# Splitting the hidden activations of a fused FFN into three bf16 parts instead of two fp32r parts

## The diff under test

h is kept as three bf16 parts instead of two fp32r parts. VectorE computes rest = h - high, in f32, ScalarE rounds rest to the middle part, and VectorE computes low = rest - middle. The down product multiplies all three parts, by the bf16 ternary weight as it was prepared; the cast of it to fp32r goes away. Between the operations on a block the order is h, rest, low on VectorE and relu, high, middle on ScalarE, each one block later than the one before it.

```diff
--- before.py
+++ after.py
@@ -15,7 +15,6 @@
 
 F32 = mybir.dt.float32
 BF16 = mybir.dt.bfloat16
-F32R = mybir.dt.float32r
 ACT = mybir.ActivationFunctionType
 AX = mybir.AxisListType
 
@@ -968,7 +967,7 @@
 
 
 
-SP_ = 2
+SP_ = 3
 HR = 4
 
 
@@ -983,13 +982,13 @@
         norm = Norm(c, s)
         r = s.sb("relu", [P, HR, GN])
         h = s.sb("h", [P, HR, GN])
-        hs = s.sb("hs", [P, 2, HB, SP_, GN], F32R)
-        w2r = s.sb("w2r", [P, HB, D], F32R)
+        rest = s.sb("rest", [P, HR, GN])
+        hs = s.sb("hs", [P, 2, HB, SP_, GN], BF16)
         ys = s.sb("ys", [P, 2, 2 * D])
         hp = s.ps("hp", [P, 4, GN])
         yp = s.ps("yp", [P, GT, D])
         h_filled, relu_ready, h_ready, hi_ready = s.sem("h_filled"), s.sem("relu_ready"), s.sem("h_ready"), s.sem("hi_ready")
-        lo_ready, w2r_ready = s.sem("lo_ready"), s.sem("w2r_ready")
+        rest_ready, mid_ready, lo_ready = s.sem("rest_ready"), s.sem("mid_ready"), s.sem("lo_ready")
         y_ready, ys_ready, y_used = s.sem("y_ready"), s.sem("ys_ready"), s.sem("y_used")
 
         def pairs(engine, body):
@@ -1022,7 +1021,7 @@
                             pe.wait_ge(ys_ready, g * 2 - 1 + j // 2)
                         for b in range(HB):
                             for a in range(SP_):
-                                mm = pe.matmul(yp[:, j, :], hs[:, v, b, a, j * P:(j + 1) * P], w2r[:, b, :],
+                                mm = pe.matmul(yp[:, j, :], hs[:, v, b, a, j * P:(j + 1) * P], w2T[:, b, :],
                                                start=(b == 0 and a == 0), stop=(b == HB - 1 and a == SP_ - 1))
                         if j % 2 == 1:
                             mm.then_inc(y_ready, 1)
@@ -1032,7 +1031,6 @@
                 norm.transposes(pe, 1)
                 up(1)
                 norm.transposes(pe, 2)
-                pe.wait_ge(w2r_ready, 1)
                 down(0, 0)
                 up(2)
                 with pe.Fori(1, G // 2 - 1) as m:
@@ -1051,14 +1049,13 @@
             @block.gpsimd
             def _(pool):
                 norm.pool_prologue(pool)
-                pool.tensor_copy(w2r[:, :, :], w2T[:, :, :]).then_inc(w2r_ready, 1)
                 with pool.Fori(1, G) as g:
                     norm.power(pool, g)
 
             @block.scalar
             def _(act):
                 def split(g, v):
-                    for b in range(HB + 1):
+                    for b in range(HB + 2):
                         if b < HB:
                             act.wait_ge(h_filled, g * HB + b + 1)
                             if not (isinstance(g, int) and g == 0 and b < HR):
@@ -1071,6 +1068,9 @@
                             act.copy(hs[:, v, b - 1, 0, :], h[:, (b - 1) % HR, :]).then_inc(hi_ready, 1)
                         if b == HB and not (isinstance(g, int) and g == G - 1):
                             norm.copy_out(act, g + 1, h_filled, g * HB + HB)
+                        if b >= 2:
+                            act.wait_ge(rest_ready, g * HB + b - 1)
+                            act.copy(hs[:, v, b - 2, 1, :], rest[:, (b - 2) % HR, :]).then_inc(mid_ready, 1)
 
                 norm.copy_out(act, 0)
 
@@ -1082,18 +1082,24 @@
             @block.vector
             def _(dve):
                 def split(g, v):
-                    for b in range(HB + 1):
+                    for b in range(HB + 2):
                         if b < HB:
                             dve.wait_ge(relu_ready, g * HB + b + 1)
                             if not (isinstance(g, int) and g == 0 and b < HR):
                                 dve.wait_ge(hi_ready, g * HB + b - HR + 1)
-                                dve.wait_ge(lo_ready, g * HB + b - HR + 1)
+                                dve.wait_ge(rest_ready, g * HB + b - HR + 1)
                             dve.tensor_tensor(h[:, b % HR, :], hp[:, b % 4, :], r[:, b % HR, :], ALU.mult).then_inc(h_ready, 1)
-                        if b >= 1:
+                        if 1 <= b < HB + 1:
                             dve.wait_ge(hi_ready, g * HB + b)
-                            if b == 1 and not (isinstance(g, int) and g < 2):
+                            if not (isinstance(g, int) and g == 0 and b <= HR):
+                                dve.wait_ge(lo_ready, g * HB + b - HR)
+                            dve.tensor_tensor(rest[:, (b - 1) % HR, :], h[:, (b - 1) % HR, :], hs[:, v, b - 1, 0, :],
+                                              ALU.subtract).then_inc(rest_ready, 1)
+                        if b >= 2:
+                            dve.wait_ge(mid_ready, g * HB + b - 1)
+                            if b == 2 and not (isinstance(g, int) and g < 2):
                                 dve.wait_ge(y_ready, g * 2 - 2)
-                            dve.tensor_tensor(hs[:, v, b - 1, 1, :], h[:, (b - 1) % HR, :], hs[:, v, b - 1, 0, :],
+                            dve.tensor_tensor(hs[:, v, b - 2, 2, :], rest[:, (b - 2) % HR, :], hs[:, v, b - 2, 1, :],
                                               ALU.subtract).then_inc(lo_ready, 1)
 
                 def add(g):
```

## What the kernel has to compute

```python
def _L0_ffn_ref(x, fast_b, w_fc, w_proj, u, v, gate):
    def _bitlinear(x, w_latent):
        scale = jnp.clip(jnp.mean(jnp.abs(w_latent), axis=1, keepdims=True), 1e-05, None)
        tern = jnp.clip(jnp.round(w_latent / scale), -1.0, 1.0)
        w = w_latent + (tern - w_latent)
        return x @ (w * scale).T
    h = _bitlinear(x, w_fc) + gate * (x @ v.T @ fast_b.T @ u.T)
    r = jnp.maximum(h, 0.0)
    return _bitlinear(r * r, w_proj)

x = x + mamba(x)
x = x + _L0_ffn_ref(_layernorm(x), ...)     # stage ffn1
x = x + attn(_layernorm(x))
x = x + _L0_ffn_ref(_layernorm(x), ...)     # stage ffn2
...
```

## Where the time went without the edit

| | |
|---|---|
| time, median of 3 runs | 3782.77 us (3779.09 to 3785.13) |
| profiled execution: time | 3779.09 us |
| profiled execution: span | 3777.4 us |
| PE busy | 3186.4 us (84%) |
| PEld busy | 1786.5 us (47%) |
| DVE busy | 2543.9 us (67%) |
| ACT busy | 1640.2 us (43%) |
| POOL busy | 1467.0 us (39%) |
| PE clock granted, in tenths, over 40 equal slices | 9999999999999889899898999997998998998997 |

### Its profile

How to read it: one execution, slowest core, us unless ns; L and a number is a source line. 1 busy time by engine, 2 the same in 40 slices (tenths; PEclk the granted TensorE clock), 3 DMA queues, 4 the chain that set the end, 5 groups by cost and what they waited for, 6 DMA issues and landing times. The chain is left out here.

```text
span 3777.4 us, 54026 instructions
## 1 busy us (share of the span) xinstructions
PE 3186.4 (84%) x15480; PEld 1786.5 (47%) x15481; DVE 2543.9 (67%) x4913; ACT 1640.2 (43%) x3271; POOL 1467.0 (39%) x1549
## 2 busy tenths in 40 slices
PE   7988898889679789798988999786896787998985
PEld 3333333333236543444344356554574476665564
DVE  6999899898976575684757666697245764223435
ACT  4756666666434256365555644112132232223122
POOL 4898889888820121213122100111653100001553
PEclk9999999999999889899898999997998998998997
DMA  4555545555510000000000000810243794000246
GB/s 133 143 135 136 128 137 139 126 137 133 137 36 0 16 2 2 2 2 2 2 2 1 2 1 1 226 33 2 99 146 119 185 131 60 12 16 0 72 132 209
DMA packets 357981, 283.02 MB, mean 75 GB/s; under 512 B 214026, under 2 KB 273982, under 8 KB 357728
## 3 DMA queue, kind: packets, MB, share of 16 engines
q1 hardware_dynamic: 344672, 246.43, 26.2%
q0 software_dynamic: 13056, 33.65, 2.6%
HBM read 205.69 MB, written 76.16 MB: 75 GB/s over the span
## 5 line engine op out<-in xcount | busy, mean ns | idle before, releaser
L678 POOL TENSOR_TENSOR mamba_dBu<-mamba_du,mamba_bcs 128x512 f32<-128x512 f32 x512 | 639.4, 1271 | 131.7 <-DMA mamba_bcs<-mamba_bc 92.7
L601 PE MATMUL mamba_banks<-mamba_hc,ident 128*128 128x512 f32 x1024 | 538.3, 634 | 148.2 <-DVE mamba_hc L918 148.2
L848 ACT ACTIVATE mamba_banks<-mamba_delta,mamba_a_neg 128x512 f32<-128x512 f32 x512 | 352.3, 690 | 183.9 <-DVE mamba_hc L918 172.7
L1610 DVE TENSOR_REDUCE attn_mp<-attn_banks 128x1 f32<-128x512 f32 (+3 forms) x768 | 383.5, 551 | 64.6 <-PE attn_banks L1318 43.6
L601 PEld LDWEIGHTS mamba_banks<-mamba_hc,ident 128*128 128x128 f32 x1024 | 180.6, 195 | 463.7 <-DVE mamba_hc L918 353.1
L911 DVE TENSOR_TENSOR_SCAN mamba_banks<-mamba_banks,mamba_dBu 128x512 f32<-128x512 f32 x256 | 312.2, 1220 | 60.9 <-ACT mamba_banks L848 36.2
L918 DVE TENSOR_TENSOR mamba_hc<-mamba_banks,mamba_bcs 128x512 f32<-128x512 f32 x512 | 344.0, 673 | 9.4 <-PE mamba_banks L601 9.4
L911 DVE TENSOR_TENSOR_SCAN mamba_banks<-mamba_banks,mamba_h_end,mamba_dBu 128x512 f32<-128x512 f32 x256 | 327.2, 1278 | 21.6 <-ACT mamba_banks L848 12.2
L1315 PE MATMUL attn_banks<-attn_kT,attn_qT 96*128 96x512 bf16 (+3 forms) x768 | 269.3, 370 | 12.8 <-ACT attn_kT L1499 5.3
L1330 PE MATMUL attn_banks<-attn_qT,attn_kT 98*128 98x512 bf16 (+3 forms) x768 | 243.8, 337 | 12.3 <-ACT attn_r L1518 4.8
L1013 PE MATMUL ffn_hp<-ffn_xT,ffn_w1T 128*128 128x512 f32 x512 | 230.6, 606 | 10.1 <-ACT ffn_xT L229 6.7
(11 more groups left out here) (397 smaller groups left out, 6490.3 us busy)
## 6 DMA issues: line engine op xcount, KB each, us to landing
mamba_bcs<-mamba_bc SPq DMA_DIRECT2D x256, 512.0 KB, 4.9
moe_slots_moe<-moe_pad SPq DMA_DIRECT2D x2, 9252.0 KB, 56.6
moe_xg<-moe_slots_moe SPq DMA_DIRECT2D x144, 128.5 KB, 2.1
mix_qkv<-mixA_qkv SPq DMA_DIRECT2D x8, 1536.0 KB, 5.9
mixA_y<-moe_rows SPq DMA_DIRECT2D x16, 512.0 KB, 5.8
mix_qk<-mix_qkv SPq DMA_DIRECT2D x16, 512.0 KB, 7.7
mix_v<-mix_qkv SPq DMA_DIRECT2D x16, 256.0 KB, 7.4
mix_out<-mixB_oh SPq DMA_DIRECT2D x16, 256.0 KB, 7.0
```

The costliest lines, as they stand in the source:

```text
L601: pe.matmul(banks[:, SUMS + k % PAIR, :], c.ident[:, :], hc[:, n % RING, :], start=False, stop=True, skip_group_check=True).then_inc(sem(" ...
L678: pool.tensor_tensor(dBu[:, n % RING, :], du[:, v, k, :], bcs[:, i_of(n) % 4, 0, :], ALU.mult)\
L848: act.activation(banks[:, n % RING, :], delta[:, v, k, :], ACT.Exp, scale=a_neg[:, k, st:st + 1])\
L1610: dve.tensor_reduce(mp[:, qt // GT, j, qt % GT, at // 512:at // 512 + 1], banks[:, item % SLOTS, 0:size], AX.X, ALU.max).then_inc(sem("rin ...
```

## Timing with the edit

Slower: a run takes 1.1% more time than it did.

| | before | after |
|---|---|---|
| time, median | 3782.79 us (3779.09 to 3785.13, 4 runs) | 3825.87 us (3816.81 to 3830.27, 4 runs) |
| ratio to before | | 1.0107, 95% interval 1.0089 to 1.0125 |
| span of the profiled execution | 3777.4 us | 3820.5 us |
| PE busy | 3186.4 us | 3225.9 us |
| DVE busy | 2543.9 us | 2617.6 us |

The kernel became slower by 43 us, 1.1%. The first view is the busy time of each engine in one period of ffn1, from one down product to the next, first in the kernel after, then in the kernel before; it answers to the earlier trace rows.

A forecast was written before the change was run, and what follows sets the result against it. The prediction took TensorE to bound the two ffn stages and summed 3783 + 43 for the down products + 3 for the stage starts = 3829 us, between 3814 and 3846, with a chance of 0.95 for slower.

The forecast's parts named there:

- TensorE sets the pace in the FFN stages: In both ffn stages TensorE was taken to set the pace, busy 29.66 of 30 us at granted clock 1.00.
- A bf16 matmul of 256 columns costs 0.11 us, a little less than fp32r's 0.12, not a third less: In the down product, each bf16 matmul was to give way to the next after 0.11 us, against 0.12 for fp32r.
- 2.7 us more per group, 43 us over 16 groups: Down product on TensorE's path: 96 x 0.11 = 10.5 us instead of 7.8, over the 16 groups of both stages.
- VectorE's third operation per block fits, just: Per group VectorE gains 4.8 us, against one 3.06 us wait and a 2.7 us longer period; expected just ahead.
- 3 us at the starts of the stages, where the transposed input is copied out behind a longer split: Start of each ffn stage: VectorE's 1.8 us per block against TensorE's 1.72, adding 1 to 2 us each.
- The other side: a higher granted clock gives some 45 us back elsewhere: Later slices at 8 tenths clock: cooler bf16 products might raise it, giving 3782 us; chance of faster overall 0.02.
- The rival: From the experiments: VectorE's and ScalarE's longer split sets the ffn period, TensorE only fits into it; no chance given.

## Review

### Why the prediction was right

The main cause: TensorE paces both FFN stages, and the change gives it 96 bf16 matmuls per group of 512 tokens in place of 64 fp32r matmuls. From the start of the down product to the next up product that is 10.48 us in place of 7.74. The period of a group grew from 22.88 to 25.71 us, and the kernel from 3782.8 to 3825.9 us (predicted: 3829, between 3814 and 3846). With the third matmul put alone onto two bf16 parts, and no further vector work, the kernel took 44 us more than before; with all of the further vector work and the third matmul left out, it took 12 us less than before.

- **TensorE sets the pace in the FFN stages.** Right. In one period before, TensorE was busy for 22.55 of 22.90 us, and after for 25.35 of 25.70 us. Its wait for VectorE stayed at 0.33 to 0.35 us per period in every kernel tried.
- **A bf16 matmul of 256 columns costs 0.11 us, a little less than fp32r's 0.12, not a third less.** Right, and this step carries the sign. With three passes in place of two, a price lower by a third would have been neutral; the measured prices are 0.1092 and 0.1209 us, so three bf16 passes cost 3 x 0.1092 = 0.328 us where two fp32r passes cost 0.242. With bf16 parts and two matmuls the kernel took 15 us less than before (ratio 0.9961, 0.9944 to 0.9978), which is all that the cheaper type has to give. The price was there to be read in the attention stage of the kernel before, where a bf16 matmul of the same 256 columns, with 96 rows of weights in place of 128, gave way to the next after 0.11 us. The Trainium skill, "TensorE: Matmul & The Clock Gate", section "Back-to-back issue gap", lists 262 cycles for 256 columns at 2.4 GHz; worked out from that, an estimate of 109.2 ns. The trace after agrees, at a granted clock of 1.00 (10.48 us / 96 = 109.2 ns).
- **2.7 us more per group, 43 us over 16 groups.** Nearly. The prediction took 96 x 0.11 as 10.5 us and the down product before as 7.8; its own rounded prices give 10.56 - 7.68 = 2.88 us, so its 2.7 lies closer to the measured 2.74 us than the working would bring it. To these 2.74 us, 43.8 us in all, 0.08 us came between the transposes and the first bf16 matmul of a group, which the prediction had not counted. ffn1 and ffn2 became longer by 22.10 and 23.13 us, 45.2 us together. The 1 us between the two stages lies in the first up product, which took 15.70 us in ffn1 after and 16.55 before (16.72 and 16.57 in ffn2); from the first transpose of ffn1 to the second transposes the granted clock was 0.90 after and 0.82 before.
- **VectorE's third operation per block fits, just.** It fits, but with more room than that: the prediction counted one wait of 3.06 us and 2.7 us of longer period against 4.8 us of work, which leaves 1 us. It missed VectorE's other wait, 2.09 us for the first half of the down product. VectorE's operations follow at 0.60 us, so eight more fill 4.8 us. They took up the wait for the first half of the down product (2.09 us before, none after) and most of the time by which the period became longer; the wait for the second half is still there, 3.39 us. With the third matmul left out as well, VectorE had no wait left at either half, and the period was still TensorE's, 22.22 us, against 22.21 us with the short split.
- **3 us at the starts of the stages, where the transposed input is copied out behind a longer split.** The mechanism was right and the size too large. In each stage TensorE's wait for that copy grew from 2.16 to 2.59 us and the second up product from 14.00 to 14.21 us: 0.64 us per stage, 1.3 us together. The wait was 2.58 us in ffn1 with the longer split and two matmuls, and 2.16 us with the short split whatever the matmuls.
- **The other side: a higher granted clock gives some 45 us back elsewhere.** (3829 less 45 is 3784 us; the prediction has 3782.) It did not do so in the trace: the attention stage between the two FFN stages took 914.38 us before and 914.51 after, at a granted clock of 0.90 both times, and the stages behind 2 us more, at 0.91 both times. The 4.3 us less ahead of ffn1 lie in a stretch that no edit reaches; over the traces of all six kernels ffn1 begins between 1078.8 and 1085.8 us, so they are taken as variation from execution to execution.

Part of the closeness is luck. The two FFN stages brought 45.2 us where 43 + 3 = 46 were forecast, but of these 1.3 us came at the starts and 43.9 elsewhere: one term was 1.7 us too large and the other 0.9 too small. The stretches outside the FFN stages, which the prediction left at nothing, were 2.1 us shorter in the profiled executions. The lower end of the range, 3814 us, was given without a working.

The rival was that the longer split on VectorE and ScalarE brings the time. It is refuted by the run that keeps the whole split and leaves out the third matmul, 3766.6 us against 3778.2 us for the kernel before on the same chip.

### What to carry to other kernels

Where TensorE paces a stage, price a change of type by passes times the distance between two matmuls of that very shape, read from starts in a timeline and not from the duration of one: here 2 x 0.121 us of fp32r against 3 x 0.109 us of bf16. A narrower type that needs three passes in place of two must win a third per pass to break even. Ask separately whether the further vector work fits, and add up all of the waits that the engine has in one period. Here it had two for the down product, 5.15 us together; with 2.83 us of longer period and 4.8 us of further work that adds up to 3.2 us left, and the trace shows 3.39.

### What the runs showed of the hardware

At 256 moving columns and a granted clock of 1.00 a matmul with fp32r parts comes every 0.121 us and one with bf16 parts every 0.109 us, the same for 64 and for 96 in a row. The weight load beside it is recorded with 192 ns for fp32r and 98 ns for bf16, while the distance differs by 0.012 us only. The Trainium skill, "TensorE: Matmul & The Clock Gate", section "Weight-path perf modes — Fast Weight Load (FWL) and DoubleRow", has a faster load for 128 weights of any type but FP32. The trace agrees with that, 192 against 98 ns, if fp32r counts as FP32 there; the trace lists these loads as f32. Whether the load is what costs fp32r the 0.012 us is argued, not shown: no run changed the load alone.

The switch from f32 transposes to bf16 matmuls cost 0.08 us more than that to fp32r matmuls: from the first transpose to the first matmul 0.87 to 0.88 us went by in every kernel with bf16 parts that was run, and 0.79 to 0.80 us with 64 and with 96 fp32r matmuls. Where a down product stood right behind the f32 matmuls of an up product, once per stage, the difference was larger: in ffn1 the two began 13.73 to 13.74 us apart with bf16 parts and 13.33 to 13.34 us with fp32r parts.
